# Scan stage: 16-bit float pairs for the projections, another order for the second and third pair, and a merged softplus

**Trace summary.** The page is one execution under the profiler, slowest core; times in us unless marked ns, Lnnn a source line. Parts: engine busy times, 40 slices in busy tenths (PEclk is TensorE's granted clock), DMA queues, the critical chain, the costliest instruction groups (busy, mean ns, idle before and its releaser), DMA issues.

```text
span 2547.4 us, 56243 instructions
## 1 busy us (share of the span) xinstructions
PE 2247.6 (88%) x22202; PEld 1748.9 (69%) x22202; DVE 1796.2 (71%) x5453; ACT 1037.9 (41%) x3115; POOL 643.3 (25%) x506
## 2 busy tenths in 40 slices
PE   6888888856999995896799999999889999999997
PEld 5777777745888884564576666776667667766675
DVE  5555555566777764896667778777885787777784
ACT  2333333312323321443434555445442554455552
POOL 0000000005333213541433123331351234322330
PEclk9999999999999997997889999999998999999999
DMA  3000000004333213331000000000000000000000
GB/s 140 11 11 12 11 11 11 11 8 113 85 86 116 81 34 93 114 91 67 1 1 1 1 1 1 1 1 24 11 23 16 17 14 17 12 11 18 13 17 17
DMA packets 63443, 84.35 MB, mean 33 GB/s; under 512 B 13972, under 2 KB 51432, under 8 KB 63192
## 3 DMA queue, kind: packets, MB, share of 16 engines
q1 hardware_dynamic: 56664, 63.65, 8.1%
q0 software_dynamic: 6528, 17.25, 2.5%
HBM read 59.38 MB, written 21.50 MB: 32 GB/s over the span
## 4 chain that ended last, share of the span: by engine, by line
PE 31%; DVE 16%; ACT 4%; issue 2%; POOL 0%; DMA 0%; ACTq 0%; DVEq 0%; POOLq 0%
PE bank L1423 6%; PE bank L1439 5%; PE bank L1497 4%; PE bank L1396 3%; PE bank L1473 3%; PE bank L1486 2%; DVE qk_rows L1685 2%; DVE ss L1690 2%; PE bank L1466 2%; PE bank L1464 2%; PE bank L1452 1%; DVE xn_raw L1757 1%; DVE pr L1718 1%; DVE rs L1689 1%; DVE rs L1688 1%
## 5 line engine op out<-in xcount | busy, mean ns | idle before, releaser
L1341 POOL TENSOR_TENSOR qk_rows<-qk_rows,rs 128x512 f32<-128x512 f32 x128 | 165.1, 1290 | 810.8 <-DVE rs L1689 810.8
L675 ACT ACTIVATE gelu<-p_h,b 128x360 f32<-128x360 f32 x192 | 107.8, 561 | 274.2 <-PE p_h L616 272.0
L1718 DVE CUSTOM_DVE_ANT_0 pr<-bank,mask 128x128 f32<-128x128 f32 (+1 forms) x512 | 158.3, 349 | 64.5 <-PE bank L1466 62.5
L1396 PE MATMUL bank<-wqkv_hi,hs_hi 128*128 128x512 f32 x384 | 165.7, 432 | 13.0 <-DVE wqkv_lo L1262 13.0
L1423 PE MATMUL bank<-xn_hi,w1f_hi 128*128 128x512 f32 (+1 forms) x352 | 147.4, 419 | 27.2 <-ACT on L1591 21.7
L746 POOL DMA_INDIRECT rin<-h_rows,tok x72 | 113.5, 1576 | 223.9 <-PE p_t L602 175.9
L1614 ACT ACTIVATE sq<-bank 128x512 f32<-128x512 f32 x128 | 76.5, 598 | 223.2 <-PE bank L1396 180.2
L230 ACT ACTIVATE t_f<-p_f 128x32 f32<-128x32 f32 x256 | 50.6, 198 | 268.4 <-PE p_f L158 268.4
L630 PE MATMUL p_y<-w_hi,hid_hi 128*120 128x256 f16 x576 | 157.0, 273 | 0.0
L630 PE MATMUL p_y<-w_hi,hid_lo 128*120 128x256 f16 x576 | 157.0, 273 | 0.0
L630 PE MATMUL p_y<-w_lo,hid_hi 128*120 128x256 f16 x576 | 157.0, 273 | 0.0
(11 more groups left out here) (297 smaller groups left out, 7244.2 us busy)
## 6 DMA issues: line engine op xcount, KB each, us to landing
w_raw<-in_L_ffn_W SPq DMA_DIRECT2D x16, 1024.0 KB, 9.7
expert_rows<-yout SPq DMA_DIRECT2D x24, 360.0 KB, 3.1
xt<-in_xT_tb SPq DMA_DIRECT2D x4, 1024.0 KB, 9.8
h_rows<-rows SPq DMA_DIRECT2D x32, 128.0 KB, 1.7
xr<-in_x_rows SPq DMA_DIRECT2D x8, 512.0 KB, 5.8
x_kept<-x SPq DMA_DIRECT2D x16, 256.0 KB, 2.9
x_chunk<-x_kept SPq DMA_DIRECT2D x16, 256.0 KB, 2.8
out_features<-x SPq DMA_DIRECT2D x16, 256.0 KB, 2.2
```

The source lines that it names most:

```text
L675: nc.scalar.activation(gelu[u % 3][:, :], p_h[u % 3][:, :], ACT.Gelu, bias=b1[c // CPE][:, j:j + 1], scale=1.0 / E_SCALE).then_inc(gelu_re ...
L1341: nc.gpsimd.tensor_tensor(t, t, rs[m % 2][:, :], ALU.add).then_inc(added, 1)
L1396: last = mm(bank[QB(m)][:, :], tok, wqkv[b][:, k, w * INNER:(w + 1) * INNER], start=(k == 0 and a + b == 0), stop=(k == KD - 1 and a == 1))
L1718: last = V.tensor_tensor_reduce(out=pr[g][b % 3][:, i:j], in0=bank[S_BANKS[g]][:, i:j], in1=mask[:, i:j], scale=-1.0, scalar=3e38, op0=ALU ...
```

**Old kernel.**

| | value |
|---|---|
| median of 3 runs | 2551.14 us |
| profiled execution, its own time | 2549.51 us |
| span of its trace | 2547.4 us |
| TensorE matmul busy | 2247.6 us (88%) |
| VectorE busy | 1796.2 us (71%) |
| ScalarE busy | 1037.9 us (41%) |
| GpSimd busy | 643.3 us (25%) |
| mean granted TensorE clock | 0.97 |

**Computes.**

```python
x_pad = jnp.pad(x, ((0, 0), (K - 1, 0), (0, 0)))
conv = conv_b + sum((x_pad[:, k:k + L, :] * conv_w[k, 0] for k in range(K)))
proj = conv @ Wp + bp
B_t = jax.nn.softplus(proj[..., :N])
C_t = jnp.tanh(proj[..., N:])
u = x @ Ws + bs
A = -jax.nn.softplus(A_log)
dt = jax.nn.softplus(dt_log)
decay = 1.0 + dt * A
# for each position t:
state = decay * state + dt * b_t * u_t
y_t = c_t * state
# and then
y @ Wo + bo
```

**Modification.** The weights and data of the projection's three matmuls become pairs of 16-bit floats (before, pairs in the rounded 32-bit format F32R); the products are kept 16 times larger and scaled back on ScalarE. The positive part and the addition of softplus become one VectorE operation. On VectorE `convolve` of the second pair comes ahead of `combine` of the third, and on TensorE the third pair's transposes come behind the second pair's projection. On ScalarE the last two pairs' `body` both come ahead of their `out`.

```diff
@@ -764,6 +764,7 @@
 PAD = 15
 LP = L + PAD
 NS = 64
+S_SCALE = 16.0
 TAPS = B
 PAIR = 2
 NP_ = B // PAIR
@@ -795,14 +796,15 @@
     sem = lambda n: ctx.enter_context(nc.semaphore(n))
     x1, x2 = mem["x1"], mem["x2"]
     wp, ws, wo_s, cnd, cb, bp, bs, bo, logs = mem["scan_constants"]
-    wpr = split("wpk", [P, TAPS, 2 * NS])
-    wpk = wpr[2]
+    wpk = sb("wpk", [P, TAPS, 2 * NS])
+    wpr = [sb(f"wpk_{h}", [P, TAPS, 2 * NS], F16) for h in ("hi", "lo")]
+    cnd_up = sb("cnd_up", [P, KD, TAPS]); cb_up = sb("cb_up", [P, 1])
     sp_a = sb("sp_a", [NS, 2]); sp_e = sb("sp_e", [NS, 2]); sp_l = sb("sp_l", [NS, 2]); sp_v = sb("sp_v", [NS, 2])
     prod = sb("prod", [NS, 1]); decay = sb("decay", [NS, L]); bias = sb("bias_bc", [P, 1])
     conv = [sb(f"conv{q}", [P, PAIR, L]) for q in range(2)]
     zz = [sb(f"zz{q}", [NS, C2]) for q in range(2)]; az = sb("az", [NS, C2]); ez = sb("ez", [NS, C2]); lz = [sb(f"lz{q}", [NS, C2]) for q in range(2)]
     ct = [sb(f"ct{q}", [NS, C2]) for q in range(2)]; uu = [sb(f"uu{q}", [NS, C2]) for q in range(2)]
-    rz = sb("rz", [NS, C2]); bt = sb("bt", [NS, C2]); d1 = sb("d1", [NS, C2]); st = sb("st", [NS, C2])
+    bt = sb("bt", [NS, C2]); d1 = sb("d1", [NS, C2]); st = sb("st", [NS, C2])
     yy = [sb(f"yy{q}", [NS, C2]) for q in range(2)]
     p_bc = [pb(f"p_bc{q}", [P, C2]) for q in range(2)]
     p_uu = pb("p_uu", [P, C2])
@@ -816,7 +818,7 @@
     yk = [[sb(f"yk{k}_{j}", [P, D]) for j in range(TILES)] for k in range(TOP)]
     xr = [sb(f"xr{q}", [P, TILES, D]) for q in range(2)]
     half = [sb(f"half{j}", [P, D]) for j in range(TILES)]
-    x1r = [sb(f"x1_{h}", [P, B, LP], F32R) for h in ("hi", "lo")]
+    x1r = [sb(f"x1_{h}", [P, B, LP], F16) for h in ("hi", "lo")]
     XO = 2 * PAIR
     whole = [sb(f"whole{j}", [P, D]) for j in range(TILES)]
     gathered = [sem(f"gathered{j}") for j in range(TILES)]
@@ -827,7 +829,7 @@
     sp_step = sem("sp_step")
     part, conv_ready, bc_sum, u_sum = sem("part"), sem("conv_ready"), sem("bc_sum"), sem("u_sum")
     z_ready, abs_ready, exp_ready, ln_ready, ct_ready, u_ready = sem("z_ready"), sem("abs_ready"), sem("exp_ready"), sem("ln_ready"), sem("ct_ready"), sem("u_ready")
-    relu_ready, b_ready, d_ready, st_ready, yy_ready = sem("relu_ready"), sem("b_ready"), sem("d_ready"), sem("st_ready"), sem("yy_ready")
+    b_ready, d_ready, st_ready, yy_ready = sem("b_ready"), sem("d_ready"), sem("st_ready"), sem("yy_ready")
     x2_sum, x2_ready, saved = sem("x2_sum"), sem("x2_ready"), sem("x1_saved")
     blk = ctx.enter_context(nc.Block())
     col = lambda a: a.rearrange("(k p) -> p k", p=P)
@@ -873,7 +875,7 @@
 
             pool.wait_ge(x1_out, XO * (n + 1))
             b = slice(n * PAIR, (n + 1) * PAIR)
-            pool.tensor_tensor(x1r[1][:, b, PAD:LP], x1[:, 1, b, PAD:LP], x1r[0][:, b, PAD:LP].bitcast(F32), ALU.subtract).then_inc(x1_split, 1)
+            pool.tensor_tensor(x1r[1][:, b, PAD:LP], x1[:, 1, b, PAD:LP], x1r[0][:, b, PAD:LP], ALU.subtract).then_inc(x1_split, 1)
 
         fetch(0)
         for k in range(KD):
@@ -915,8 +917,8 @@
             n = 2 * i + q
             act.wait_ge(bc_sum, n + 1)
             act.wait_ge(yy_ready, n + 1)
-            nc.scalar.activation(zz[q][:, :], p_bc[q][0:NS, :], ACT.Identity, bias=bias[0:NS, :]).then_inc(z_ready, 1)
-            nc.scalar.activation(ct[q][:, :], p_bc[q][NS:P, :], ACT.Tanh, bias=bias[NS:P, :]).then_inc(ct_ready, 1)
+            nc.scalar.activation(zz[q][:, :], p_bc[q][0:NS, :], ACT.Identity, bias=bias[0:NS, :], scale=1.0 / S_SCALE).then_inc(z_ready, 1)
+            nc.scalar.activation(ct[q][:, :], p_bc[q][NS:P, :], ACT.Tanh, bias=bias[NS:P, :], scale=1.0 / S_SCALE).then_inc(ct_ready, 1)
             act.wait_ge(z_ready, n + 1)
             nc.scalar.activation(az[:, :], zz[q][:, :], ACT.Abs).then_inc(abs_ready, 1)
             act.wait_ge(abs_ready, n + 1)
@@ -942,6 +944,7 @@
                 out(i, q)
         for q in range(2):
             body(NP_ // 2 - 1, q)
+        for q in range(2):
             out(NP_ // 2 - 1, q)
 
     @blk.vector
@@ -949,11 +952,13 @@
         V = nc.vector
         dve.wait_ge(loaded, 16 * LOADS)
         for k in range(TAPS):
-            V.tensor_scalar(wpk[:, k, :], wp[:, 1, :], cnd[:, 1, k:k + 1], None, ALU.mult).then_inc(setup, 1)
+            V.tensor_scalar(wpk[:, k, :], wp[:, 1, :], cnd[:, 1, k:k + 1], S_SCALE, ALU.mult, ALU.mult).then_inc(setup, 1)
+        V.tensor_scalar(cnd_up[:, :, :], cnd[:, :, :], S_SCALE, None, ALU.mult)
+        V.tensor_scalar(cb_up[:, :], cb[:, 0:1], S_SCALE, None, ALU.mult)
         dve.wait_ge(setup, TAPS)
         V.tensor_copy(wpr[0][:, :, :], wpk[:, :, :]).then_inc(setup, 1)
         dve.wait_ge(setup, TAPS + 1)
-        V.tensor_tensor(wpr[1][:, :, :], wpk[:, :, :], wpr[0][:, :, :].bitcast(F32), ALU.subtract).then_inc(setup, 1)
+        V.tensor_tensor(wpr[1][:, :, :], wpk[:, :, :], wpr[0][:, :, :], ALU.subtract).then_inc(setup, 1)
         V.memset(decay[:, :], 1.0).then_inc(setup, 1)
 
         V.tensor_scalar(sp_v[:, :], logs[:, :], 0.0, None, ALU.max).then_inc(setup, 1)
@@ -991,24 +996,21 @@
                 a = acc[k % 2]
                 if k < 2:
                     if k == 0:
-                        V.tensor_scalar(a[:, :, :], tap(0, i * 2 + q, k), cnd[:, 0, k:k + 1], cb[:, 0:1], ALU.mult, ALU.add).then_inc(part, 1)
+                        V.tensor_scalar(a[:, :, :], tap(0, i * 2 + q, k), cnd_up[:, 0, k:k + 1], cb_up[:, 0:1], ALU.mult, ALU.add).then_inc(part, 1)
                     else:
-                        V.tensor_scalar(a[:, :, :], tap(0, i * 2 + q, k), cnd[:, 0, k:k + 1], None, ALU.mult).then_inc(part, 1)
+                        V.tensor_scalar(a[:, :, :], tap(0, i * 2 + q, k), cnd_up[:, 0, k:k + 1], None, ALU.mult).then_inc(part, 1)
                 else:
                     dve.wait_ge(part, TAPS * n + k - 1)
                     to = conv[q] if k == TAPS - 2 else a
-                    V.scalar_tensor_tensor(to[:, :, :], tap(0, i * 2 + q, k), cnd[:, 0, k:k + 1],
+                    V.scalar_tensor_tensor(to[:, :, :], tap(0, i * 2 + q, k), cnd_up[:, 0, k:k + 1],
                                            a[:, :, :], ALU.mult, ALU.add).then_inc(part, 1)
             dve.wait_ge(part, TAPS * n + TAPS)
             V.tensor_tensor(conv[q][:, :, :], conv[q][:, :, :], acc[1][:, :, :], ALU.add).then_inc(conv_ready, 1)
 
         def step(i, q):
             n = 2 * i + q
-            dve.wait_ge(z_ready, n + 1)
-            V.tensor_scalar(rz[:, :], zz[q][:, :], 0.0, None, ALU.max).then_inc(relu_ready, 1)
-            dve.wait_ge(relu_ready, n + 1)
             dve.wait_ge(ln_ready, n + 1)
-            V.tensor_tensor(bt[:, :], rz[:, :], lz[q][:, :], ALU.add).then_inc(b_ready, 1)
+            V.scalar_tensor_tensor(bt[:, :], zz[q][:, :], 0.0, lz[q][:, :], ALU.max, ALU.add).then_inc(b_ready, 1)
             dve.wait_ge(b_ready, n + 1)
             dve.wait_ge(u_ready, n + 1)
             V.scalar_tensor_tensor(d1[:, :], bt[:, :], sp_v[:, 1:2], uu[q][:, :], ALU.mult, ALU.mult).then_inc(d_ready, 1)
@@ -1029,8 +1031,12 @@
         convolve(0, 0)
         combine(1, 1)
         for i in range(NP_ // 2 - 1):
-            combine(i * 2 + 2, 0)
-            convolve(i, 1)
+            if i == 0:
+                convolve(0, 1)
+                combine(2, 0)
+            else:
+                combine(i * 2 + 2, 0)
+                convolve(i, 1)
             step(i, 0)
             combine(i * 2 + 3, 1)
             convolve(i + 1, 0)
@@ -1067,13 +1073,16 @@
                 for a, b in HALVES:
                     nc.tensor.matmul(p_bc[q][:, :], wpr[a][:, k, :], x1r[b][:, bass.ds(n * PAIR, PAIR), k:k + L],
                                      start=(k == 0 and a + b == 0), stop=False)
-                if k in (3, 8) and more:
+                if k in (3, 8) and more and n != 1:
                     turn(n + 1, k // 8)
             pe.wait_ge(conv_ready, n + 1)
             nc.tensor.matmul(p_bc[q][:, :], wp[:, 0, :], conv[q][:, :, :], start=False, stop=True).then_inc(bc_sum, 1)
             for k in range(KD):
                 last = nc.tensor.matmul(p_u[q], ws[:, k, :], tap(k, n, PAD), start=(k == 0), stop=(k == KD - 1))
             last.then_inc(u_sum, 1)
+            if n == 1:
+                for s in range(PAIR):
+                    turn(2, s)
 
         def out(i, q):
             n = 2 * i + q
```

**Effect.** New time over old: 0.9976, so close to no change.

| | before | after |
|---|---|---|
| median of 9 runs | 2553.11 us (2549.8 to 2555.99) | 2546.83 us (2543.53 to 2549.45) |
| ratio to before, 95% interval | | 0.9976, 0.9966 to 0.9986 |
| profiled execution, its own time | 2549.51 us | 2543.53 us |
| span of its trace | 2547.4 us | 2541.4 us |
| VectorE busy | 1796.2 us | 1795.7 us |

The kernel became faster by 6.3 us between the medians; by the interval the gain lies between 3.6 and 8.7 us. The nine runs before include the three of the start. The profiled execution of after is the fastest of its nine.

What follows compares the result with a forecast made beforehand. VectorE was taken to set the pace in the middle of the scan. Terms of 4.4 + 3 + 0.5 - 0.4 = 7.5 us off 2551.1 gave 2543.6 us, range 2538.5 to 2548.5.

Steps and rivals of the forecast that it cites:

- the order on ScalarE at the end of the scan: Tail: the eighth pair's first ScalarE operation no longer waits behind the seventh pair's output copies; 4.4 us gained.
- the band of 0.3%: Whole kernel: time within 0.3% of before, chance 0.46; faster by more 0.50, slower by more 0.04.
- faster projections: Middle of the scan: faster projection matmuls alone gain nothing, as VectorE sets the pace there.
- the removed maximum: Middle of the scan: merging it with the addition saves VectorE 0.52 us per pair, about 2 us over five steps.
- a further microsecond: Tail: the eighth projection comes up to 3 us earlier, of which the middle's 2 us are a part.
- the reordering at the fill: Fill: moves a wait to the fourth pair's gathers; no gain or half a microsecond lost, entered as -0.4 us.
- faster output matmuls at the end: Tail: the last output matmuls, 3.78 us after 10.18 us idle, may run faster after a shorter gap; half a microsecond.
- The strongest risk: Attention stage: TensorE's clock stays at half some 20 us more, 10 us lost against 7.5 gained, 2553.6 us; no separate chance.
- The sum: Whole kernel: 4.4 + 3 + 0.5 - 0.4 = 7.5 us off 2551.1, all of it reaching the end.

**Why the prediction was right, and where its sizes were off.**

The main cause of the gain is the order on ScalarE at the end of the scan. Before, the eighth pair's first softplus operation stood behind the seventh pair's output copies and began 5.41 us after the start of its projection's last matmuls; after, 1.06 us. From those matmuls to the transfer that opens the attention stage it took 19.74 us before and 15.33 after. With this order alone, put into the kernel before, the time fell by 4.6 us (ratio 0.9981, 0.9972 to 0.9990); with it alone taken from the kernel after, 2551.06 us remained beside 2551.19 for the kernel before (0.9986 to 1.0004). The whole change gained 6.3 us (0.9976, 0.9966 to 0.9986). That is 0.24%, inside the band of 0.3% to which the prediction gave a chance of 0.46; over 0.3%, to which it gave 0.50, did not come.

Point by point:

- The prediction gave 4.4 us to this order, read from the gap between the end of the projection and the softplus. The traces show 4.41.
- The prediction held that VectorE sets the pace in the middle, so that faster projections gain nothing there and the removed maximum about 2 us. The stretch from the third pair's convolution to the end of the eighth's went from 101.53 to 99.14 us. With the maximum as an operation of its own again it took 101.39, with the fast projections kept. So 2.3 us belong to the merged operation. Between two convolutions VectorE needed 6.48 us in place of 6.94, and at the sixth pair 4.87 in place of 5.46. The average of 0.52 us that was read for the maximum mixed seven operations of 0.41 us with one of 1.31.
- The prediction gave the tail a further microsecond from a projection that ends sooner after the last convolution. That delay went from 1.96 to 1.06 us, and with the 32-bit pairs put back it was 2.01. This 0.9 us is all of the gain in the scan's length that the format can be shown to bring.
- The prediction held that the reordering at the fill moves a wait and gains nothing, and that it may cost half a microsecond. The third pair's combination ended at 1044.5 us, where 1045 was estimated, and the fourth pair's gathers began behind it; the third pair's convolution started 68.42 us into the scan, 68.59 before. With the old order at the fill it was 68.27 and 67.93. The mechanism held, but the loss was sized too small: the other three traces with the reordered fill, of the kernels with softplus in two operations, with ScalarE's old order and with the 32-bit pairs, lost 1.4, 3.3 and 3.7 us against 68.42. Of this 0.6, 1.7 and 1.9 us are late rows of the fourth pair's last gather: they came 2.51, 3.52 and 3.73 us after its issue ended, 1.87 in the kernel after. In all three the third pair's transfers to memory were issued while that gather still was; the kernel after issued them 0.96 us later than the gather's end. The rest, 0.9 to 2.0 us, was lost earlier, mostly in the first projection: 11 to 14 of its matmuls ran at half clock, 0.43 us from one to the next instead of 0.22, and in the trace of the kernel after only seven, the fewest of all eight traces; in the last of the three the 32-bit format adds under 1 us. So its fill shows the reordering at its best, which is luck. Why the rows are late was not isolated. With the old fill put back and timed the whole kernel took 2545.72 us (ratio 0.9974), no difference that can be told from the change as it is.
- The prediction counted half a microsecond for faster output matmuls at the end, after a shorter gap. It did not come. After 5.77 us of idleness, where it had been 10.18, the last four still took 3.78 us, at a granted clock of 0.50 both times. This is a step that failed.
- The strongest risk that the prediction named, a TensorE clock that stays at half for some 20 us more of the attention stage, did not come: the stage took 1366.0 us of the span before and 1366.7 after.

The sum was 7.5 us and the profiled scan gained 7.87, but the medians differ by 6.3. That the scan lies so near the sum is in part luck: the missing half microsecond of the output matmuls was made up by a fill that gained 0.17 where 0.4 was to be lost. Of the 7.87 us the two profiled spans show 6.0, as in the trace after the scan began 1.2 us later and the attention stage took 0.7 longer. The predicted 2543.6 us stood on a median of 2551.1 for the kernel before, which became 2553.1 over nine runs; that is 2.0 of the 3.2 us by which the forecast was low. The other 1.2 us stays open. A slower fill in some executions, as in three of the four traces that have the reordering, would do it, but most timed runs have no trace; and outside the scan, where all these kernels are the same, the scan's start lay anywhere from 989.6 to 992.1 us and the attention stage took 1365.5 to 1368.9 us in the eight traces, which is spread enough.

**What to carry to other kernels.**

At the end of a pipelined loop look at what each engine's list puts ahead of the last item's longest chain. A copy that nobody needs soon, placed before it, costs its whole wait: here 4.4 us, more than an operation taken from the busiest engine in every round. A wait that is filled with other work is a gain only if nothing later waits on the work that was pushed back; follow the buffer that the pushed-back work sets free.

**What was not expected of the hardware.**

VectorE's operations slow down beside GpSimd's in a way that depends on the operation and on where its operands lie. The sixth pair's step coincides with GpSimd's work for the attention stage. The timeline of the kernel after, below it that of the kernel after with ScalarE's old order, where the step came at another moment of that work, and last that of the kernel before:

```profile
1139.45 1.16 POOL L878 TENSOR_TENSOR x_lo<-x,x_hi 128x512 f16<-128x512 f32 x1 [15.37 <-ACT x_hi L914]
1139.94 0.73 DVE L1005 SCALAR_TENSOR_TENSOR conv<-x,cnd_up,p_acc 128x512 f32<-128x512 f32 x1
...
1141.69 2.77 POOL L1164 TENSOR_TENSOR hs_lo<-x,hs_hi 128x514 fp32r<-128x514 f32 x2
1141.98 1.52 DVE L1013 SCALAR_TENSOR_TENSOR bt<-zz,lz 64x512 f32<-64x512 f32 x1
1143.54 1.47 DVE L1016 SCALAR_TENSOR_TENSOR d<-bt,sp_v,uu 64x512 f32<-64x512 f32 x1
1145.04 1.26 DVE L1020 TENSOR_TENSOR_SCAN st<-decay,d 64x256 f32<-64x256 f32 x2
```

```profile
1147.85 2.59 DVE L1019 TENSOR_TENSOR_SCAN st<-decay,d 64x256 f32<-64x256 f32 x2
1148.26 3.08 POOL L1163 TENSOR_TENSOR hs_lo<-x,hs_hi 128x514 fp32r<-128x514 f32 x2
1150.48 1.40 DVE L1024 TENSOR_TENSOR yy<-st,ct 64x512 f32<-64x512 f32 x1
```

```profile
1124.49 0.41 DVE L1008 TENSOR_SCALAR rz<-zz 64x512 f32<-64x512 f32 x1
...
1142.55 2.54 POOL L1155 TENSOR_TENSOR hs_lo<-x,hs_hi 128x514 fp32r<-128x514 f32 x2
1142.81 1.31 DVE L1008 TENSOR_SCALAR rz<-zz 64x512 f32<-64x512 f32 x1
1144.16 1.47 DVE L1011 TENSOR_TENSOR bt<-rz,lz 64x512 f32<-64x512 f32 x1
```

Two operations with both inputs in SBUF take 1.52 and 1.47 us in the first, where the seventh pair's take 0.67 and 0.74; in the second it hits the scan and the product, 2.59 and 1.40 us against 1.26 and 0.68. The convolution, whose second input is in PSUM, took its usual 0.73 us beside GpSimd's subtraction. The Trainium skill, "SBUF — State Buffer", section "Who interferes with whom", states that an operation of VectorE with two SBUF inputs contends with a GpSimd instruction that reads SBUF, and one with at most one such input, outside certain fast modes, does not. For two inputs and for the convolution these traces agree. But the maximum of the kernel before, which has one SBUF input, was slowed as well, from 0.41 to 1.31 us; that fits only if it ran in one of the fast modes, which the traces do not name. The contention is also why the middle was some 1.5 us longer in the kernel with the 32-bit pairs and in the one with ScalarE's old order (100.79 and 100.61 us): more of their steps met GpSimd's work. In the second, the merged operation took 1.32 us at the third pair, beside GpSimd's subtraction, and 0.68 in the kernel after.

The wait of 5.01 us that the reordering covers was one for late rows too. In the kernel before the second pair's transfers to memory were issued among the third pair's gathers:

```profile
1030.56 0.88 SPq L856 DMA_DIRECT2D x_kept<-x  x2
...
1031.48 1.00 POOL L869 DMA_INDIRECT yk<-expert_rows,get_seq  x1 [0.31 <-issue]
```

That gather's issue ended at 1032.48, and VectorE had to wait for the rows until 1037.21, 4.73 us later; the two blocks of rows ahead came 1.92 and 1.83 us after their gathers' issue. The three other traces with the old fill show 4.2 to 4.9 us at this place. The transfers and the late rows came together each time; no run moved the transfers alone, so the cause is not shown.

TensorE's clock also fell once where it had not before: after the same 1.65 us of idleness ahead of the sixth pair's output, the kernel before ran on at 1.00 and the kernel before with only ScalarE's new order came out at half, with a mean of 0.66 from 1150 to 1160 us. The last matmuls of its eighth projection began 5.14 us after the convolution, where it was 1.96.
